# Two 64-column mask products, and channel scores two units behind the queries

### What does this kernel compute?

```python
x = x + attn_a(layernorm(x))   # 16 heads of 8 channels over 1024 tokens, causal
x = x + ffn(layernorm(x))      # 8 experts, each takes the 512 tokens with the highest scores
x = x + attn_b(layernorm(x))   # per head an 8x8 softmax over channels
x = x + ffn(layernorm(x))

# attn_a
scores = einsum('bhqd,bhkd->bhqk', q, k) / sqrt(8)
scores = where(causal, scores, -inf)
out = einsum('bhqk,bhkd->bhqd', softmax(scores), v)

# attn_b: q and k are divided by (1e-4 + their norm over the 8 channels of a head / sqrt(8))
scores = einsum('bnsh,bnsk->bnhk', q, k / sqrt(S))
o = einsum('bnhk,bnsk->bnsh', softmax(scores), v)
```

### Which lines change?

The first mask product is cut from 128 to 64 columns. The quarter that it no longer reaches (first 64 queries, last 64 keys of a diagonal block) is set by the second product: row 63 of the triangle is all zeros, and in new copies of both operands it carries ones for the first 64 queries and the negative number for all 64 columns. GpSimd makes these copies at the start. In the channel attention the scores of unit s-2 instead of s-1 follow the queries and keys of unit s, and the buffers `qkn` become three.

```diff
+    low_id, low_cut = sb("low_id", [P, P], BF16), sb("low_cut", [P, 64], BF16)
...
-    qkn = [over_a("p0", [4, 2, D]) for h in range(2)]
+    taken["p1"] = 0
+    qkn = [over_a(("p0", "p0", "p1")[i], [4, 2, D]) for i in range(3)]
...
-            gp.memset(halves_cut[:, 64:P], NEG)
+            gp.memset(low_id[:, 0:64], 0.0)
...
-            gp.tensor_tensor(halves_cut[:, 0:64], halves_cut[:, 0:64], cut_low[:], ALU.add).then_inc(gp_const, 1)
+            link(gp.tensor_tensor(halves_cut[:, 0:64], halves_cut[:, 0:64], cut_low[:], ALU.add))
+            gp.tensor_copy(low_id[:, 64:P], halves_id[:, 0:64])
+            link(gp.tensor_copy(low_cut[:], halves_cut[:, 0:64]))
+            for last in (63, 127):
+
+                keep(low_id[:, 0:64], [[0, 64]], -last, 1, op=ALU.not_equal, fill=1.0)
+                link(keep(low_id[:, 64:P], [[0, 64]], -last, 1, op=ALU.not_equal, fill=0.0))
+                ins = keep(low_cut[:], [[0, 64]], -last, 1, op=ALU.not_equal, fill=NEG)
+                if last == 63:
+                    link(ins)
+            ins.then_inc(gp_const, 1)
...
-                reached(act, cs_ps, u - 1)
-                act.activation(qkn[h][:, :, 0, :],
+                reached(act, cs_ps, u - 2)
+                act.activation(qkn[u % 3][:, :, 0, :],
...
-                        pe.matmul(bank[:, last:last + P], halves_id[low:low + 64, 0:P], halves_cut[low:low + 64, :],
+                        pe.matmul(bank[:, last:last + 64], halves_id[low:low + 64, 0:P], halves_cut[low:low + 64, 0:64],
                                   start=False, stop=False)
-                        ins = pe.matmul(bank[:, last + 64:last + P], halves_id[low:low + 64, 64:64 + P],
-                                        halves_cut[low:low + 64, 0:64], start=False, stop=True)
+                        ins = pe.matmul(bank[:, last + 64:last + P], low_id[low:low + 64, :], low_cut[low:low + 64, :],
+                                        start=False, stop=True)
...
                 queries_and_keys(s)
-                if s > 0:
-                    channel_scores(s - 1)
+                if s > 1:
+                    channel_scores(s - 2)
             through_output(0)
+            channel_scores(2 * B - 2)
             channel_scores(2 * B - 1)
             from_values(0)
```

More of the change, by code:

```diff
@@ L1125, in scaled_keys @@
                 keys = ps[:, 2 + 2 * h:4 + 2 * h, :].rearrange("p a (m s k d) -> p (a m) s k d", m=2, s=2, d=DH)[:, :, 1]
-                dve.tensor_tensor(qkn[h][:, :, 1, :].rearrange("p n (k d) -> p n k d", d=DH), keys,
+                dve.tensor_tensor(qkn[u % 3][:, :, 1, :].rearrange("p n (k d) -> p n k d", d=DH), keys,
                                   qkrec[:].rearrange("p n (k o) -> p n k o", o=1).broadcast_to([P, 4, H, DH]),
@@ L1687, in channel_scores @@
                 for n in range(4):
-                    ins = pe.matmul(ps[:, CSB[g], b * P:(b + 1) * P], qkn[h][:, n, 0, :], qkn[h][:, n, 1, :],
+                    ins = pe.matmul(ps[:, CSB[g], b * P:(b + 1) * P], qkn[u % 3][:, n, 0, :], qkn[u % 3][:, n, 1, :],
                                     start=(h == 0 and n == 0), stop=(h == 1 and n == 3))
```

### Where does the old version spend its time?

How to read it: one execution, slowest core, us unless ns; L and a number is a source line. 1 busy time by engine, 2 the same in 40 slices (tenths; PEclk the granted TensorE clock), 3 DMA queues, 4 the chain that set the end, 5 groups by cost and what they waited for, 6 DMA issues and landing times. The chain is left out here.

```text
span 952.1 us, 16308 instructions
## 1 busy us (share of the span) xinstructions
PE 691.4 (73%) x5714; PEld 379.4 (40%) x5714; DVE 678.3 (71%) x1929; ACT 431.2 (45%) x656; POOL 364.5 (38%) x540
## 2 busy tenths in 40 slices
PE   5888999989999899989976433887327771178870
PEld 3543444334334434434414322554226660045540
DVE  5997999989999899988924678453156678865430
ACT  3715777766777577766773220222214430012220
POOL 6853222222222322222221003787643050067865
PEclk9957999999999999989989556899867796579996
DMA  4631111121112201121005551344230051014432
GB/s 111 218 114 35 35 40 42 54 78 35 47 47 71 70 29 43 43 90 36 13 13 158 179 173 42 67 89 73 26 96 1 1 155 55 0 40 73 92 53 22
DMA packets 64722, 63.29 MB, mean 66 GB/s; under 512 B 7291, under 2 KB 53381, under 8 KB 64645
## 3 DMA queue, kind: packets, MB, share of 16 engines
q1 hardware_dynamic: 53380, 53.89, 17.8%
q0 software_dynamic: 11264, 8.40, 6.6%
HBM read 35.40 MB, written 26.48 MB: 65 GB/s over the span
## 5 line engine op out<-in xcount | busy, mean ns | idle before, releaser
L882 DVE TENSOR_REDUCE blockmax<-ps 128x4 f32<-128x512 f32 x576 | 359.7, 683 | 42.5 <-PE ps L1433 20.8
L1253 ACT ACTIVATE probs<-ps 128x1024 f32<-128x1024 f32 (+3 forms) x384 | 292.1, 809 | 139.8 <-PE ps L1469 133.5
L1433 PE MATMUL ps<-ka,qa 48*128 48x256 bf16 (+3 forms) x960 | 202.1, 307 | 15.0 <-DVE blockmax L882 10.4
L574 POOL TENSOR_SCALAR_AFFINE_SELECT probs<-probs 128x512 f32<-128x512 f32 x128 | 81.0, 634 | 275.2 <-ACT probs L1253 275.2
L1485 PE MATMUL ps<-probs,vaug 128*32 128x512 f32 (+3 forms) x1536 | 168.5, 511 | 10.4 <-ACT probs L1253 6.4
L1469 PE MATMUL ps<-qa,ka 51*128 51x512 bf16 (+3 forms) x768 | 152.0, 338 | 1.7 <-ACT probs L1253 1.4
L745 POOL DMA_INDIRECT probs<-xn_dram,idx x64 | 62.2, 971 | 144.2 <-issue 85.2
L1469 PEld LDWEIGHTS ps<-qa,ka 51*128 51x128 bf16 x768 | 47.1, 94 | 135.1 <-ACT probs L1253 106.3
L1437 PE MATMUL ps<-halves_cut,halves_id 64*128 64x128 bf16 x512 | 98.9, 226 | 0.0
L1433 PEld LDWEIGHTS ps<-ka,qa 48*128 48x128 bf16 x960 | 82.3, 97 | 35.9 <-DVE blockmax L882 31.5
L1439 PE MATMUL ps<-halves_cut,halves_id 64*128 64x64 bf16 x512 | 87.8, 194 | 0.0
(11 more groups left out here) (256 smaller groups left out, 1033.6 us busy)
## 6 DMA issues: line engine op xcount, KB each, us to landing
o_dram<-osum SPq DMA_DIRECT2D x16, 256.0 KB, 2.0
xn_dram<-probs SPq DMA_DIRECT2D x16, 256.0 KB, 2.7
qa<-q_dram SPq DMA_DIRECT2D x32, 96.0 KB
ka<-k_dram SPq DMA_DIRECT2D x32, 96.0 KB
V<-wp_dram SPq DMA_DIRECT2D x8, 384.0 KB, 3.1
AO<-wp_dram SPq DMA_DIRECT2D x8, 384.0 KB, 3.2
X<-in_L_attn_a_x_dram SPq DMA_DIRECT2D x4, 512.0 KB, 7.0
qa<-q_dram SPq DMA_DIRECT2D x32, 64.0 KB
```

The source lines that it names most:

```text
L574: return gp.affine_select(out=out, in_=out, pattern=pattern, base=base, channel_multiplier=mult, compare_op=op, fill=fill)
L882: dve.tensor_reduce(blockmax[c][:, maxima_at(c, n):maxima_at(c, n) + 4], bank.rearrange("p (k c) -> p k c", k=4), AX.X, ALU.max).then_inc( ...
L1253: act.activation(probs[t % NP][:, 2 * pr:2 * pr + 2, off:512], ps[:, 2 * pr:2 * pr + 2, off:512], ACT.Exp, scale=SCALE).then_inc(exp_ok, 1)
L1433: ins = pe.matmul(bank[:, at * P:(at + k) * P], qa[par][mine, jp, qb * P:(qb + 1) * P], ka[par][mine, jp, kb * P:(kb + k) * P], start=True ...
```

### How long did it take before?

| what | value |
|---|---|
| time, median of 3 | 956.87 us |
| the profiled execution: its time, its span | 953.85 us, 952.1 us |
| busy: TensorE, VectorE, ScalarE, GpSimd | 691.4, 678.3, 431.2, 364.5 us |
| stretch 100 to 300 us (causal attention): TensorE, VectorE busy, granted clock | 180.34, 181.05 us, 0.99 |
| stretch 300 to 500 us: the same | 176.32, 162.12 us, 0.97 |
| stretch 700 to 720 us (begin of the channel attention): the same | 11.51, 14.73 us, 0.69 |

### Did it help?

The edit hardly moved the run time (+0.33%).

| | before | after |
|---|---|---|
| time, median | 957.35 us (20 runs) | 960.68 us (20 runs) |
| ratio to before, 95% interval | | 1.0033 (1.0017 to 1.005) |
| the profiled execution: its time, its span | 953.85, 952.1 us | 956.80, 955.1 us |
| busy: TensorE, VectorE | 691.4, 678.3 us | 693.3, 679.5 us |
| maxima of the causal attention, first to last start | 51.7 to 478.5 us | 51.7 to 486.7 us |

The kernel is slower by 3.3 us (0.17 to 0.5%). Two changes of opposite sign hide in that: the causal attention takes 8.2 us longer in the profiled execution, the stretch of the channel attention, from the first turn to the first mixer (VectorE's first step behind the channel softmax), 7.1 us less (50.9 and 43.8 us), and the stretches between and behind add some 2 us.

A forecast was written before the change was run, and what follows sets the result against it. VectorE's maxima and TensorE were taken to limit each other in the causal attention, a chain ending in VectorE's sums to limit the channel attention; 956.9 - 3.5 - 6.3 = 947.1, so 947 us, range 938 to 955.

The forecast's parts named there:

- the mask's gain: Causal attention: first mask product falls from 218 to 188 ns, 13.6 us in all; 3.5 us taken off the time.
- The way to the other side: Causal attention: shorter products leave TensorE waiting more, clock falls for a tenth, about 968 us; slower by over 1%: 0.05.
- The channel part: Channel attention: queries and keys start at once; scores and turn leave the chain ending in VectorE's sums, 6.3 us.
- The start: At the start: GpSimd's added copies and selections, about 2.4 us, fit into its 3.10 us of waiting for the statistics.

### Why was the prediction wrong?

The prediction was 947 us, with 938 to 955; measured were 960.68 against 957.35. It added two gains, 3.5 us from shorter mask products and 6.3 us from channel scores moved out of a chain.

**What failed: taking the mask's gain at an unchanged clock.** This is the main cause of the outcome. The narrow mask alone makes the kernel 9.5 us slower (967.11 as against 957.62 us, ratio 1.007 to 1.0126). VectorE's row maxima nearly fill their engine in the causal attention, and TensorE hands it their scores through a ring of three PSUM banks; part of what TensorE saves it spends waiting for a bank there (30.1 us ahead of its score products and transposes between 100 and 520 us, as against 25.1). With 64 columns less in every diagonal block, the clock granted to TensorE fell to its lower level seven times instead of three between 100 and 500 us, each time within 2.5 us behind a transpose of the row maxima, ahead of which or behind which TensorE had waited 0.17 to 2.15 us; time at the lower level went from some 17 to some 48 us. One fall of about 7 us cost about 2.8 us of VectorE's work. Two runs show that activity, not the products' form, is the cause: with 64 columns of zeros added to the second mask product, or with two products of 512 columns that add zeros put where TensorE waits, the clock was back at 0.98 and the kernel took 952.65 and 953.02 us. Work added brought the time down.

The Trainium skill, page "TensorE: Matmul & The Clock Gate", section "A second HAM failure mode: psum-queue depth-cycling", tells of a kernel that cycles through PSUM banks, idles briefly between groups of matmuls, and so swings between the two clocks. The trace agrees: on the ring of three banks, with waits of 0.17 to 2.15 us, the clock swung seven times and its mean was 0.94.

**The size of the mask's gain at equal clock is an estimate only.** Two pairs of executions, one pair with the old mask and one with the narrow one, price each us more at the lower level at about 0.41 us. The maxima ran over 435.0 us after; with 31 us less at the lower level that would be about 435.0 - 0.41 x 31 = 422.3, some 4.5 us below the 426.8 of before. So the lost clock took about 12.7 us (estimates both). The 3.5 us forecast comes close, but in part by luck: it was a judged share of 13.6 us that the shorter products were to save, and no row gave that share. The product itself, forecast to fall from 218 to 188 ns, took 191 ns where the clock was back at 0.98. And of VectorE's 36.3 us of waiting before the maxima, said to be nearly all for score products, 19.4 us were for these and 15.5 us for the second mask product. No run shows the gain in the kernel's time: the two kernels with work added took 952.65 and 953.02 us, the new order of the channel scores alone 953.38 us.

**The way to the other side was named and put too low.** The prediction had, as its strongest way to a slower end, that TensorE would wait more and the clock fall for a tenth of the attention, with 968 us and a chance of 0.05. The additional time at the lower level was 31 of 409 us, 8%. The outcome itself, slower by 0.3%, lies in the class within 1%, to which it gave 0.44, but as the sum of a loss and a gain that nearly cancel. The profile of before held the warning: a clock of 0.97 to 0.99, that is three falls already, one of them in a wait of 2.12 us ahead of a transpose of the row maxima.

**The channel part held, with the clock's help.** The forecast was that queries and keys, started as soon as the keys are scaled, take channel scores and the turn of a later unit (TensorE's transposes) out of the chain that ends in VectorE's sums, worth 2.3 + 2.3 + 1.7 us at the three places where it closes. They do start then, and VectorE's waits ahead of the sums there went from 3.36, 3.35 and 0.97 us to none, 0.42 and none. The stretch from the first turn to the first mixer (VectorE's first step behind the channel softmax) fell by 7.1 us (50.9 to 43.8), against 6.3 forecast. But its granted clock rose from 0.80 to 0.89, which had not been forecast, and how much of the 7.1 us that gave isn't shown; in the kernel with the products of zeros added to the attention, the new order took 45.7 us at a clock of 0.84. Timed alone the channel part gave 4.2 us (2.8 to 7.8); the forecast lies inside. Together, 9.5 - 4.2 = 5.3 us for the two parts alone stands against 3.3 us measured for both, within what the intervals allow.

**The start held.** The new constants took 2.44 us of GpSimd's 3.10 us of slack; about 2.4 had been forecast.

What stays open: which amount of activity keeps the clock was not measured, why a fall follows one such wait and not another like it isn't known, and why one execution of the same code falls oftener than another isn't settled.

### What carries over to other kernels?

Where another engine sets the pace, work taken off TensorE can turn into waits, and if the granted clock already dips now and then, its falls can cost more than the work did, as here: read the clock stretch by stretch first, and look at what stands ahead of each fall. A useless product put into a wait of TensorE is a quick test of whether the clock is what one pays for. Time the parts of a change alone: here +9.5 and -4.2 us were hidden in +3.3.

### What had not been expected

Waits as short as 0.17 and 0.35 us, around a single transpose and among products that otherwise follow closely, stood ahead of a fall of the clock, where almost the same place with 64 columns more per diagonal block kept it once and lost it another time. With the same attention code the time at the lower level was some 17 us in one profiled execution and 34 in another, and the maxima 7.0 us longer, about as much as the kernel scatters from run to run (952.04 to 960.75 us before the change).
